# A two-layer mixture of experts around windowed attention: routed results scattered to token order tile by tile

**Profiler page.** The page is one execution under the profiler, slowest core; times in us unless marked ns, Lnnn a source line. Parts: engine busy times, 40 slices in busy tenths (PEclk is TensorE's granted clock), DMA queues, the critical chain, the costliest instruction groups (busy, mean ns, idle before and its releaser), DMA issues.

```text
span 393.1 us, 14213 instructions
## 1 busy us (share of the span) xinstructions
PE 351.4 (89%) x4927; PEld 325.9 (83%) x4927; DVE 269.9 (69%) x841; ACT 205.4 (52%) x502; POOL 168.5 (43%) x183
## 2 busy tenths in 40 slices
PE   7989998999999777979999999879858899999992
PEld 7889997999998665868778887779748899999992
DVE  4988785566678664996757288876945756667573
ACT  1232365566664446768678377734514556654330
POOL 4657674000276156853094004867440000671374
PEclk9699999999999979999999579998969999999997
DMA  8981233222343126300220121112133122342233
GB/s 248 417 161 52 67 97 106 85 62 79 77 116 88 47 55 152 75 23 3 47 49 13 24 55 40 37 50 83 48 89 97 58 62 76 107 116 62 55 80 88
DMA packets 43533, 32.92 MB, mean 84 GB/s; under 512 B 5392, under 2 KB 40784, under 8 KB 43216
## 3 DMA queue, kind: packets, MB, share of 16 engines
q1 hardware_dynamic: 39088, 23.25, 20.7%
q0 software_dynamic: 4096, 8.40, 7.8%
q10 hardware_dynamic: 288, 0.44, 0.4%
HBM read 15.77 MB, written 11.86 MB: 70 GB/s over the span
## 4 chain that ended last, share of the span: by engine, by line
PE 56%; DVE 12%; issue 10%; POOL 9%; SPq 4%; DMA 4%; ACT 4%; POOLq 0%; DVEq 0%
PE ps L723 16%; PE ps L707 15%; POOL got L411 7%; PE ps L799 7%; PE ps L778 6%; PE ps L753 4%; PE ps L639 2%; ACT prob L537 2%; SPq L315 2%; PE ps L690 2%; SPq L316 2%; DVE act L1325 1%; DVE prob_t L1386 1%; DMA expert_out<-yall 1%; DMA x<-x_in 1%
## 5 line engine op out<-in xcount | busy, mean ns | idle before, releaser
L723 PE MATMUL ps<-w,act 128*128 (+1 forms) x880 | 122.7, 284 | 5.4 <-issue 3.4
L511 ACT ACTIVATE th<-ps 128x512 f32<-128x512 f32 x110 | 65.6, 596 | 103.4 <-PE ps L707 103.3
L723 PEld LDWEIGHTS ps<-w,act 128*128 128x128 f32 x880 | 109.8, 196 | 10.4 <-issue 6.2
L411 POOL DMA_INDIRECT got<-expert_out,out_slot_i x64 | 61.0, 953 | 120.9 <-DMA expert_out<-yall 101.7
L1325 DVE SCALAR_TENSOR_TENSOR act<-th,ps 128x512 f32<-128x512 f32 x110 | 75.4, 686 | 29.8 <-ACT th L511 28.3
L707 PE MATMUL ps<-xt,w1u 128*128 128x128 f32 x624 | 84.0, 278 | 3.1 <-issue 3.0
L397 POOL DMA_INDIRECT expert_rows<-xn,slot_i x64 | 62.5, 976 | 50.8 <-DVE slot_i L1081 33.0
L707 PEld LDWEIGHTS ps<-xt,w1u 128*128 128x128 f32 x624 | 76.9, 194 | 4.8 <-issue 4.6
L537 ACT ACTIVATE prob<-ps,nmx 128x96 f32<-128x96 f32 x256 | 62.1, 380 | 28.4 <-DVE nmx L1378 28.4
L503 ACT ACTIVATE w1u<-w 128x512 f32 x78 | 49.1, 630 | 19.5 <-issue 15.1
L778 PE MATMUL ps<-cst,prob 128*128 128x128 f32 x256 | 41.8, 297 | 6.7 <-DVE prob_t L1386 4.3
(11 more groups left out here) (109 smaller groups left out, 317.6 us busy)
## 6 DMA issues: line engine op xcount, KB each, us to landing
xrow<-expert_rows SPq DMA_DIRECT2D x78, 64.0 KB, 1.9
expert_out<-yall SPq DMA_DIRECT2D x16, 256.0 KB, 2.3
vwin<-vsb SPq DMA_DIRECT2D x44, 72.0 KB
w<-w1t SPq DMA_DIRECT2D x1, 2048.0 KB, 11.1
w<-w2t SPq DMA_DIRECT2D x1, 2048.0 KB, 14.6
expert_rows<-xn,slot_i POOLq DMA_INDIRECT x64, 2.2
expert_rows<-zero SPq DMA_DIRECT2D x16, 64.0 KB
got<-expert_out,out_slot_i POOLq DMA_INDIRECT x64, 2.6
```

The lines of the kernel that those rows point to most:

```text
L411: pool.indirect_dma_start(out=got[:, k, t, :], out_offset=None, in_=yrows[0:(ROUTED if b else FIRST) * P, :], in_offset=bass.IndirectOffse ...
L511: s.activation(th[:, k, :], ps[:, H_BANK + k, :], ACT.Tanh, scale=0.5).then_inc(th_ready, 1)
L723: last = pe.matmul(ps[:, Y_BANK + i % 2, 0:D], act[:, i % 2, c * P:(c + 1) * P], w, start=(c == 0), stop=(c == KCH - 1))
```

**Old kernel.**

- time, median of 3: 402.05 us (398.14 to 402.71)
- profiled execution, its own time: 395.0 us
- its span from the first to the last instruction: 393.1 us
- mean granted TensorE clock: 0.946
- TensorE matmul busy: 351.4 us (89%)
- VectorE busy: 269.9 us (69%)
- ScalarE busy: 205.4 us (52%)
- GpSimd busy: 168.5 us (43%)
- chain that ended last: PE 56%, DVE 12%, issue 10%, POOL 9%, SyncE's queue 4%, DMA 4%, ACT 4%

**Computes.**

```python
def _L0_ffn_ref(x, shared_w1, shared_w2, experts_w1, experts_w2, gate_w):
    x_flat = x.reshape(T, D)
    shared = jnp.einsum('th,hd->td', jax.nn.silu(jnp.einsum('td,dh->th', x_flat, shared_w1.T)), shared_w2.T)
    top_k_gates, top_k_idx = jax.lax.top_k(x_flat @ gate_w.T, TOP_K)       # 2 of 8
    top_k_gates = jax.nn.softmax(top_k_gates, axis=1)
    gates = gates.at[jnp.arange(T)[:, None], top_k_idx].set(top_k_gates)
    h = jnp.einsum('td,ehd->teh', x_flat, experts_w1)                      # 128 -> 512
    expert_out = jnp.einsum('teh,edh->ted', jax.nn.silu(h), experts_w2)    # 512 -> 128
    selected = jnp.einsum('ted,te->td', expert_out, gates)
    return (shared + selected).reshape(B, S, D)

x = x + 0.5 * _L0_ffn_ref(_layernorm(x), ...)
x = x + _L0_attn_ref(_layernorm(x), ...)          # 16 heads of 8, chunks of 32, keys of three chunks
x = x + 0.5 * _L0_ffn_ref(_layernorm(x), ...)
```

**Patch.** Each scattered row becomes 130 wide: besides its 128 values it carries twice its token number (HOME) and the rank code of the token's first expert (RANK). For each routed tile VectorE computes the row of the result in DRAM, HOME plus 1 if the tile's expert isn't the token's first, and GpSimd scatters the finished tile there, to token order. The two results of each token then lie next to each other, and SyncE reads a batch back with four plain transfers of 256 KB. The computation of output slots, the stores in list order and the gathers are gone. The tails are filled from an input with unused home rows instead of zeros. The list of tiles is computed on all 128 partitions instead of one. In the first layer 15 shared units come ahead of the routed ones and one behind; in the second 8 come ahead and 8 behind. In the last units of the second layer VectorE adds two tiles in a unit, where it added one.

```diff
-FRONT, LEAD = B * TILES, 3
+FRONT, LEAD = B * TILES - 1, TILES
+AFTER = 3
+WIDTH = D + 2
+HOME, RANK = D, D + 1
...
+    put("home", 2 * (np.arange(B * TILES)[None, :] * P + p[:, None]))
...
+def blank_rows():
+    c = np.zeros(((NEXP + SPARE) * P, WIDTH), np.float32)
+    c[:, HOME] = 2 * (B * S + np.arange(len(c)))
+    return c
...
-        yrows = nc.dram_tensor("expert_out", (ROUTED * P, D), f32).ap()
+        yrows = nc.dram_tensor("expert_out", (2 * (B * S + (NEXP + SPARE) * P), D), f32).ap()
...
             def load_rows(r, j):
                 no = r * ROUTED + j
                 if no >= 4:
                     sp.wait_ge(xt_turned, no - 3)
+                    sp.wait_ge(home_ready, no - 3)
...
-            def store_y(r, lo, hi):
-
-                sp.wait_ge(y_copied, unit_no(r, ROUTED0[r]) + hi)
-                sp.dma_start(yrows[lo * P:hi * P, :].rearrange("(t p) d -> p t d", p=P),
-                             yall[:, lo:hi, :]).then_inc(y_stored[lo >= FIRST], 16)
...
+            def load_back(f, b):
+
+                if f * B + b:
+                    sp.wait_ge(combined, (f * B + b) * TILES)
+                sp.wait_ge(y_placed[0], 16 * FIRST * (f + 1))
+                if b:
+                    sp.wait_ge(y_placed[1], 16 * (ROUTED - FIRST) * (f + 1))
+                for i in range(TILES // 2):
+                    lo = 2 * (b * TILES + 2 * i) * P
+                    sp.dma_start(got[:, 2 * i:2 * i + 2, :, :].rearrange("p t k d -> p t (k d)"),
+                                 yrows[lo:lo + 4 * P, :].rearrange("(t p k) d -> p t (k d)", p=P, k=2))\
+                      .then_inc(got_in[i], 16)
...
-                sp.dma_start(rows[bass.ds(at, P), :], zero[:, :]).then_inc(cleared, 16)
-
-            BEHIND = 5
+                sp.dma_start(rows[bass.ds(at, P), :], blanks[e * P:(e + 1) * P, :]).then_inc(cleared, 16)
             CLEAR_AHEAD_OF = {6: range(0, 3), 7: range(3, 6), 8: range(6, NEXP)}
+            BACK_BEHIND = FIRST + 5
...
                     load_rows(r, j)
-                    if j >= BEHIND:
-                        store_behind(r, j - BEHIND)
+                    if j == BACK_BEHIND:
+                        load_back(r, 0)
...
             sp.wait_ge(pad_set, 4)
-            for h in range(2):
-                windows(0, h)
+            windows(0, 0)
+            load_back(0, 1)
+            windows(0, 1)
...
             for b, lo, n in pieces:
+                if (b, lo) == (1, 0):
+                    load_back(1, 1)
...
-            def gather(f, b, lo, hi):
...
-                for t in range(lo, hi):
-                    for k in range(2):
-                        pool.indirect_dma_start(
-                            out=got[:, k, t, :], out_offset=None, in_=yrows[0:(ROUTED if b else FIRST) * P, :],
-                            in_offset=bass.IndirectOffsetOnAxis(ap=out_slot_i[:, b, k, t:t + 1], axis=0)).then_inc(gathered[t], 16)
+            def place_y(r, lo, hi):
+
+                for j in range(lo, hi):
+                    pool.wait_ge(home_ready, r * ROUTED + j + 1)
+                    pool.wait_ge(y_copied, unit_no(r, ROUTED0[r] + j) + 1)
+                    pool.indirect_dma_start(
+                        out=yrows, out_offset=bass.IndirectOffsetOnAxis(ap=home[:, j:j + 1], axis=0),
+                        in_=yall[:, j, :], in_offset=None).then_inc(y_placed[j >= FIRST], 16)
...
             scatter(0, 0, 0, TILES)
             scatter(1, 1, 0, TILES)
-            gather(0, 0, 0, 6)
+            place_y(0, 0, 32)
             rstd_half(A_B0, 0, 0)
-            gather(0, 0, 6, TILES)
+            place_y(0, 32, ROUTED - 2)
+            for no in range(2):
+                spread_q(no)
             rstd_half(A_B0, 0, 1)
-            for no in range(HALF):
+            place_y(0, ROUTED - 2, ROUTED)
+            for no in range(2, TILES):
                 spread_q(no)
-            gather(0, 1, 0, HALF)
-            for no in range(HALF, TILES):
-                spread_q(no)
-            gather(0, 1, HALF, TILES)
...
-            gather(1, 0, 0, TILES)
-            gather(1, 1, 0, TILES)
+            pool.wait_ge(combined, B * TILES)
+            place_y(1, 0, ROUTED)
...
+            def row_home(r, no, at, slot):
+
+                v.wait_ge(xt_ready, no + 1)
+                v.scalar_tensor_tensor(home[:, at], xrow[:, slot, RANK:WIDTH], tile_rank[:, at],
+                                       xrow[:, slot, HOME:RANK], ALU.not_equal, ALU.add).then_inc(home_ready, 1)
...
             def routed_units(r, lo, hi):
-                with v.Fori(lo, hi - 1, 2) as i:
-                    for j in range(2):
+                with v.Fori(lo, hi - 3, 4) as i:
+                    for j in range(4):
                         k = (lo + j) % 2
                         copy_xt(r, i + (routed_no(r, 0) + j + 1), 1 - k)
                         silu(i + (unit_no(r, 0) + j), k)
                         take_y(r, i + (j - 1), 1 - k, True)
+                        row_home(r, i + (routed_no(r, 0) + j + 1), bass.ds(i + (j + 1 - ROUTED0[r]), 1),
+                                 routed_no(r, lo + j + 1) % 4)
...
-            COMBINED_AT = {33: 0, 35: 1, 36: 2, 37: 3, 38: 4, 40: 5, 41: 6, 42: 7}
-            LAST_COMBINED_AT = {49: 0, 50: 1, 51: 2, 52: 3, 53: 4, 54: 5}
+            COMBINED_AT = {36: 0, 37: 1, 38: 2, 39: 3, 40: 4, 41: 5, 42: 6, 43: 7}
+            LAST_COMBINED_AT = {51: 0, 52: 2, 53: 4, 54: 6}
```

More of the change, by code:

```diff
@@ L37 @@
            ("qmask", HG), ("rank", NEXP), ("cum", NEXP * NEXP), ("tile_no", ROUTED),
-           ("region", NEXP), ("region_row", NEXP),
+           ("region", NEXP), ("region_row", NEXP), ("home", B * TILES),
            ("neg_half", TILES)]
@@ L85, in sem @@
             return ctx.enter_context(nc.semaphore(name))
-        rows = nc.dram_tensor("expert_rows", ((NEXP * REGION + SPARE) * P, D), f32).ap()
-        yrows = nc.dram_tensor("expert_out", (ROUTED * P, D), f32).ap()
+        rows = nc.dram_tensor("expert_rows", ((NEXP * REGION + SPARE) * P, WIDTH), f32).ap()
+        yrows = nc.dram_tensor("expert_out", (2 * (B * S + (NEXP + SPARE) * P), D), f32).ap()
         cst = sb("cst", [P, NCONST])
@@ L142, in macaron_kernel @@
         slot_i = sb("slot_i", [P, B, 2, TILES], i32)
[L143 to L147, removed]
+        jumped = sb("jumped", [P, ROUTED])
+        tile_a = sb("tile_a", [P, ROUTED], i32)
+        tile_e = sb("tile_e", [P, ROUTED], i32)
+        tile_rank = sb("tile_rank", [P, ROUTED])
+        home = sb("home", [P, ROUTED], i32)
         clear_at = sb("clear_at", [1, NEXP], i32)
-        xrow = sb("xrow", [P, 4, D])
+        xrow = sb("xrow", [P, 4, WIDTH])
         xt = sb("xt", [P, 2, P])
@@ L200, in macaron_kernel @@
             "xt_turned xt_ready w1u_ready h_ready th_ready act_ready y_ready y_copied")
-        y_stored = [sem(f"y_stored{part}") for part in range(2)]
-        gathered = [sem(f"gathered{t}") for t in range(TILES)]
+        y_placed = [sem(f"y_placed{part}") for part in range(2)]
+        got_in = [sem(f"got_in{i}") for i in range(TILES // 2)]
         added, combined, stored = sems("added combined stored")
@@ L257, in _ @@
                 sp.dma_start(dst[:, :], src).then_inc(qkv_in, 16)
+            sp.dma_start(rows[NEXP * REGION * P:, :], blanks[NEXP * P:, :]).then_inc(zeroed, 16)
+            sp.wait_ge(zero_set, 1)
             sp.dma_start(vwin[KEYS:, :, :, :].rearrange("p r c n -> p (r c n)").rearrange("p (k d) -> p k d", d=D),
@@ L351, in _ @@
             for b, lo, n in pieces:
-                sp.wait_ge(y_copied, unit_no(1, ROUTED + b * TILES + lo + n - 1) + 1)
+                if (b, lo) == (1, 0):
+                    load_back(1, 1)
+                tile = b * TILES + lo + n - 1
+                sp.wait_ge(y_copied, unit_no(1, tile if tile < LEAD else ROUTED + tile) + 1)
                 sp.wait_ge(combined, (B + b) * TILES + lo + n)
@@ L428, in _ @@
                 rstd_half(R0B0, 0, h)
+            pool.tensor_copy(xn[:, :, HOME], const("home")).then_inc(homes_set, 1)
             pool.memset(kt[:, :, 0:W], 0.0).then_inc(preset, 1)
@@ L596, in _ @@
             s.wait_ge(w_in, 16 * 2)
-            units(0, FRONT - 1, 18)
-            routed_units(0, 18, 24)
+            units(0, FRONT - 1, 17)
+            routed_units(0, 17, FRONT + FULL - 1)
             s.wait_ge(tiles_ready, 2)
-            routed_units(0, 24, 50)
+            routed_units(0, FRONT + FULL - 1, 49)
+            units(0, 49, 50)
             copy_half(A_B0, 0, 0, SIDE_RUN)
@@ L610, in _ @@
                     exp_gap(2, 3)
-            units(1, 0, LEAD - 1)
+            units(1, 0, AFTER)
+            copy_half(R1B1, 1, 1, SIDE_RUN)
+            units(1, AFTER, LEAD - 1)
+            exp_gap(3, 5)
             s.wait_ge(tiles_ready, 3)
             units(1, LEAD - 1, LEAD)
[L614 to L617, removed]
+            routed_units(1, LEAD, LEAD + FULL - 1)
             s.wait_ge(tiles_ready, 4)
```

(116 more changed lines are left out.)

73 lines of the change are left out of this document (20 added, 53 removed).

**After the run.** New time over old: 1.0077, so slower.

The changed kernel took 399.0 us (median of 20 runs, 395.4 to 404.8), the kernel before 396.8 us (20 runs) beside it: 1.0077 times as long, 95% interval 1.0041 to 1.0113. A second set of runs gave 1.0058 (1.0000 to 1.0116). So it is slower by a little over half a per cent.

The account below looks back on a forecast made before the run. The prediction took TensorE's stream of 55 units per layer, 1.9 us each, as the bound except where it waits; -9.8 - 2 + 1.9 - 1 + 2 = -8.9 us from 402.05 gave 393 us, 8 times in 10 between 386 and 401.

Parts of the forecast that it names:

- the wait in the second layer: Second expert layer: TensorE's wait for routed tile 6 should go with 8 shared units ahead instead of 3, -9.8 us.
- The first layer's wait grows by a unit: First layer: one shared unit moves behind the routed tiles, so TensorE's wait for the second batch's scatters grows, +1.9 us.
- Load-backs that arrive late: Dropped output slots and new rank, home and load-back steps: +2 us together, mostly loads that arrive late.
- The end: Kernel's end: tail becomes one add and a store, -3.6 us, 1.6 given back for VectorE's two tiles per unit: -2 us.
- The attention's start: Attention's start: the query spreading now comes ahead of a norm step, which may give back 1 us.
- The way to a slower end that I named: Routed units: the home computation, 78 times on VectorE, lengthens each by as much as 0.28 us, 22 us in all, giving 415 us.

**Why the prediction was right or wrong.**

The main cause of the measured outcome: SyncE issues the loads of routed rows, the clearing of tails and the load-back one after another, and with four row buffers the rows came late at four places, behind the clearing and behind the first batch's load-back in each layer. That set TensorE back by 15.8 us against the kernel before, in one profiled execution of each, which outweighed 11.3 us that the change did save (7.5 us where the kernel before waited for rows in the second layer, 3.8 us at the end). With six row buffers, and the load-back spread between row loads and begun two tiles later, the setbacks shrank to 0.5 us or less and the kernel took 384.4 us, 0.972 of the kernel before, where the change as made takes 1.006 to 1.008.

The 399.0 us lie within the 386 to 401 that I gave, but by luck: I took the 8.9 us off 402.05, the median of three runs, and the median of twenty is 396.8. What I forecast was a gain of 8.9 us, and the change lost 2 to 3. Between the two spans the difference is +3.4 us, 12.3 away from the sum; the wait in the second layer makes 8.0 of that, the load-back 4.7, the clearing in the first layer 1.5, and the other terms about 2 the other way.

- **The wait in the second layer should go, -9.8 us.** This is the step that failed: it gave 1.8 us. In the kernel before, TensorE waited 4.27 us for routed tile 6, since SyncE loads it behind the clearing and the clearing needs VectorE's counts; I said that five more shared units ahead of the routed tiles would hide it. The wait for tile 6 did go, 7.5 us with the slow clock behind it, but I took it for one wait with one cause. Behind the counts comes a chain: eight clearings and three row loads, 12 to 14 us of SyncE's time for tiles that TensorE works off in 5.7 us. In the stretch from which I read the 9.8 us, tile 7 already came 0.62 us late. In the changed kernel this chain no longer waits for the counts, which stood ready 7 us before it began; it stands in SyncE's order behind the loads of tiles 4 and 5, and these wait for the buffers of tiles 0 and 1, the first routed tiles behind the shared units. So more shared units ahead gave the chain no lead over the tiles, tiles 7 and 8 came late instead, and 5.7 us were lost again. With six buffers, and nothing else of the order changed, the chain began at the counts, 7.4 us earlier; this loss was gone, and from the last shared unit ahead of the tiles to tile 8 the kernel took 9.1 us less than the one before, nearly the 9.8 that I had forecast without them.
- **The clearing got longer.** It was not in the sum. The issue of a clearing holds SyncE for 0.55 us with the source in DRAM, where it took 0.34 us with the zeros in SBUF: 1.7 us more for eight of them. No run puts the zeros back, so what this costs the kernel is not shown. Ahead of each issue SyncE loads the address into a register, and 0.7 to 1.1 us pass from the start of that load to the issue, register steps included, in both kernels. The Trainium skill's page "DMA: Bandwidth & Descriptors", section "Latency and other measured facts", gives a floor of about 600 ns for a `tensor_load`. In the changed kernel's trace the records of these loads take 0.26 to 0.39 us, below that floor.
- **The first layer's wait grows by a unit, +1.9 us.** The right direction and too small: 3.4 us, and 6.0 us in the other profiled execution. I put the wait down to the second batch's scatters. But SyncE waited for no scatter in this stretch in either kernel; in the changed one it was tile 7 that came late behind the clearing, by 2.22 us, in the one before tile 8, by 0.54 us.
- **Load-backs that arrive late, within +2 us for all new steps.** The mechanism was seen, the size was wrong: four transfers of 256 KB, issued together ahead of the load of tile 29, set TensorE back by 2.3 us in the first layer and 4.4 us in the second, the slow clock behind the wait included. With them spread between the row loads, and nothing else altered, 0.6 and 0.3 us were left, and the median fell from 399.25 to 395.3 us.
- **The end, -3.6 us with 1.6 given back.** Right: from the start of VectorE's last activation step to the end the changed kernel takes 3.8 us less, and the 16 units ahead of it take 1.4 us more, 1.0 of that over the last three, in which VectorE adds two tiles at a time.
- **The attention's start, -1 us.** From the last unit of the first layer to the first of the second the changed kernel took 0.6 us less; in its first profiled execution it took 4.2 us more, at a mean granted clock of 0.83 instead of 0.89. So this gain is not shown.
- **The way to a slower end that I named**, the home computation lengthening every unit, was not what happened: it takes 0.21 us, and 15 units between the waits took 28.27 us, 28.91 before. Put right behind the copy of the rows it left the kernel at 398.5 us, not told apart from 399.25. That rows come late was the right worry, with too small a price.

**What to carry to other kernels.**

A wait that ends a chain does not vanish by starting its consumer later: ask what the chain waits for next (here a free buffer) and how long the issuing queue needs for it against the work that the buffers cover. Put bulk transfers into a queue of just-in-time loads one at a time, not as a block. After moving work off the end of a kernel, count the waits in the middle again: here TensorE's waits of 1.1 to 2.4 us were each the start of a setback of 2.3 to 5.7 us.

**What the runs showed of the hardware that was not expected.**

A copy from DRAM to DRAM held SyncE longer at its issue than a transfer of about the same size between DRAM and SBUF, either way: a median of 0.55 us for the 65 KB clearing from an input, 0.34 us for the 64 KB clearing from SBUF in the kernel before, and 0.34 us for the 65 KB load of rows to SBUF (ns: lowest, median, highest).

```profile
L325 SPq DMA_DIRECT2D expert_rows<-blanks x16: 522/550/634, 56.1 to 306.0; - x16
L316 SPq DMA_DIRECT2D expert_rows<-zero x16: 332/336/505, 54.4 to 293.2; - x16
L307 SPq DMA_DIRECT2D xrow<-expert_rows x78: 337/338/365, 45.2 to 368.5; - x78
```

A short wait of TensorE can be followed by a slow clock, and its length alone does not tell whether it will be. After the wait of 2.43 us for tile 7 groups of eight products took up to 2.07 us where they take 1.06 at full clock, and the granted clock of those ten microseconds was 0.66; after the wait of 1.07 us for tile 29 in the first layer the next products took 1.15 and 1.06. But with the home step put first a wait of 1.16 us was followed by a mean clock of 0.83 (the first row), and with the load-back spread a wait of 1.99 us by 1.00 (the second).

```profile
113.00:123.00 10.00, 9.46 (x68) 9.27 (x69) 6.78 (x23) 4.02 (x7) 3.21 (x4) 0.83 0.21 55
312.00:322.00 10.00, 7.89 (x64) 7.33 (x65) 4.88 (x14) 3.07 (x6) 2.56 (x3) 1.00 0.28 68
```
